# A spectral transformer block: keys and logits from the spectrum with F K F^T made on the chip, row norms as factors, first stage regrouped

**Trace summary.** How to read it: one execution, slowest core, us unless ns; L and a number is a source line. 1 busy time by engine, 2 the same in 40 slices (tenths; PEclk the granted TensorE clock), 3 DMA queues, 4 the chain that set the end, 5 groups by cost and what they waited for, 6 DMA issues and landing times. The chain is left out here.

```text
span 1548.7 us, 31360 instructions
## 1 busy us (share of the span) xinstructions
PE 1365.0 (88%) x9261; PEld 1191.6 (77%) x9261; DVE 1083.5 (70%) x2565; ACT 669.4 (43%) x1373; POOL 617.1 (40%) x1598
## 2 busy tenths in 40 slices
PE   4778777857999999999999999999999997399993
PEld 3666666747999999999999999999999986255551
DVE  1322222216899999999999999999999996377772
ACT  1222222122454554554544544545455443277772
POOL 2000000001365566555655665556556655302332
PEclk9789999897999999999999999999999999599997
DMA  9999999972211222212111221122112101100000
GB/s 374 428 427 430 428 427 429 427 268 90 70 70 71 69 79 73 70 69 81 71 68 69 76 74 69 68 81 69 68 69 79 59 30 42 37 1 12 10 4 5
DMA packets 58747, 210.57 MB, mean 136 GB/s; under 512 B 9413, under 2 KB 12177, under 8 KB 46289
## 3 DMA queue, kind: packets, MB, share of 16 engines
q1 hardware_dynamic: 47360, 172.29, 28.5%
q10 hardware_dynamic: 5200, 33.62, 5.4%
q0 software_dynamic: 6144, 4.14, 1.0%
HBM read 138.73 MB, written 73.07 MB: 137 GB/s over the span
## 5 line engine op out<-in xcount | busy, mean ns | idle before, releaser
L188 PE MATMUL s1b<-pg,cg 128*128 128x256 f32 x1024 | 248.7, 405 | 88.5 <-DVE cg L139 78.3
L188 PEld LDWEIGHTS s1b<-pg,cg 128*128 128x128 f32 x1024 | 206.3, 204 | 130.5 <-ACT stage L216 36.8
L428 PE MATMUL ps_kx<-xThi,Khi 128*128 128x256 f32 x1024 | 283.7, 277 | 4.0 <-DVE xTlo L680 4.0
L429 PE MATMUL ps_kx<-xTlo,Khi 128*128 128x256 f32 x1024 | 283.4, 277 | 0.0
L430 PE MATMUL ps_kx<-xThi,Klo 128*128 128x256 f32 x1024 | 283.4, 277 | 0.0
L139 DVE TENSOR_TENSOR cg<-xg,se 128x2048 f32<-128x2048 f32 x32 | 73.3, 2292 | 233.4 <-DMA pg<-in_pct_dram 226.0
L587 ACT ACTIVATE o<-h,sh,sc 128x512 f32<-128x512 f32 x128 | 97.5, 809 | 286.6 <-POOL sh L821 286.6
L428 PEld LDWEIGHTS ps_kx<-xThi,Khi 128*128 128x128 f32 x1024 | 193.2, 189 | 4.6 <-DVE xTlo L680 4.6
L429 PEld LDWEIGHTS ps_kx<-xTlo,Khi 128*128 128x128 f32 x1024 | 192.9, 188 | 0.0
L430 PEld LDWEIGHTS ps_kx<-xThi,Klo 128*128 128x128 f32 x1024 | 192.9, 188 | 0.0
L216 ACT COPY stage<-s1b 128x512 f32<-128x512 f32 x128 | 65.7, 598 | 234.3 <-PE s1b L188 234.3
(11 more groups left out here) (139 smaller groups left out, 3151.8 us busy)
## 6 DMA issues: line engine op xcount, KB each, us to landing
pg<-in_pct_dram SPq DMA_DIRECT2D x32, 2048.0 KB, 27.6
xg<-in_xs_dram SPq DMA_DIRECT2D x32, 1024.0 KB, 22.8
spec<-stage ACTq DMA_DIRECT2D x64, 512.0 KB, 8.5
xt<-spec SPq DMA_DIRECT2D x64, 512.0 KB, 3.6
out_dram<-o SPq DMA_DIRECT2D x64, 512.0 KB, 2.8
recs<-rec POOLq DMA_DIRECT2D x16, 160.0 KB, 16.5
recs<-rec,idx POOLq DMA_INDIRECT x128, 2.3
Kf<-in_K_dram SPq DMA_DIRECT2D x1, 1024.0 KB, 23.3
```

The lines of the kernel that those rows point to most:

```text
L188: last = nc.tensor.matmul(bank[(b % 2) * 4 + m // 2][:, m % 2, :], cg[:, b % 2, m * 2 + h, :], pg[:, b, m * 2 + h, :], start=(h == 0), sto ...
L428: nc.tensor.matmul(out_ap, whi, mhi, start=(j == 0), stop=False)
L429: nc.tensor.matmul(out_ap, whi, mlo, start=False, stop=False)
```

**Starting point.**

| what | value |
|---|---|
| time before, median of 3 | 1552.46 us (1550.82 to 1553.61) |
| the profiled execution: its time / its span | 1550.52 us / 1548.7 us |
| PE, PEld, DVE, ACT, POOL busy | 1365.0, 1191.6, 1083.5, 669.4, 617.1 us |
| 340 to 400 us, filling of the second stage | PE busy 42.23 us, granted clock 0.80 |
| 1290 to 1340 us, its emptying | PE busy 21.29 us, granted clock 0.75 |
| 1340 to 1549 us, third stage | PE busy 179.88 us |
| HBM over the span | 138.73 MB read, 73.07 MB written |

**Reference program.**

```python
# --- tokenizer: x (64,256,257,2) -> h (64,256,512)
coeff = jax.lax.complex(xi[..., 0], xi[..., 1]) * sqrt_eig.astype(jnp.complex64)
x = jnp.einsum('nlm,mlk->nkm', coeff, pct.astype(jnp.complex64))
h = jnp.fft.irfft(x, n=512, axis=-1, norm='forward')
# --- attention on x = layernorm(h), added to h
key = jnp.einsum('bsd,de->bse', x, K)
logits = jnp.tanh(jnp.einsum('bsd,btd->bst', key, x) + bias[0])
band = (lower[:, None] <= idx[None, :]) & (idx[None, :] < upper[:, None])
logits = (logits - 10000.0 * (1.0 - band.astype(logits.dtype))) * temperature
h = h + jnp.einsum('bst,btd->bsd', jax.nn.softmax(logits, axis=-1), x)
# --- h = h + x2 + (2 * one_hot of two digits, on the rows that a mask picks), x2 = layernorm(h);
# the digits come from 7 layers (160 wide, relu) on features decoded from x2
mask = (x_bd[..., MARK_AX] >= 0.5) & (x_bd[..., OP_MUL] >= 0.5)
```

**Change tried.**

- Stage 1: groups of 4 wave numbers instead of 8, a ring of 8, 4 sets of scaled tiles and PSUM banks instead of 2. Wave number 256 is loaded first and computed at the start, not at the end. `FT` (512x512, the inverse transform) is a new input; between groups 4 and 8 TensorE makes G = F K F^T in two products of 512x512x512 (float32), kept as `Ghi`/`Glo` in place of `Khi`/`Klo`.
- The emptying of the record list (16 DMAs) and the loads of the third stage's weights move from stage 1 to the start of stage 2; the weights' splitting into hi and lo moves to the start of stage 3.
- Stage 2: keys and logits take the spectrum itself as it lies in HBM (`xt` split into `sphi`/`splo`) with G, so `xn`, its 8 transposes on TensorE and `xThi`/`xTlo` go. Attention takes `hhi`/`hlo` of the raw `h`. The row factors 1/sigma come in later: along rows in the scale of tanh, along columns by a VectorE product `lsc` with a row `rrow` (1/sigma written to HBM and read back to all partitions), and in the scale of `pThi`/`pTlo`.
- Variances: ScalarE squares with a running sum replace `bn_stats`/`bn_aggr` of VectorE for both norms; no mean is subtracted. One VectorE operation (`tensor_tensor_reduce`) adds the band, scales and takes the extreme, in place of GpSimd's `lg` and VectorE's `lg`/`mx`; tanh and exp run in halves.
- Slot order on TensorE: keys(i), probs_T(i-1), rank(i-3), inverse DFT(i+1), logits(i), attend(i-1). The pipeline begins one slot later (-1 instead of -2).

```diff
-GM = 8
+GM = 4
 GROUPS = (MMAX - 1) // GM
-RING1 = 4
+RING1 = 8
+SETS = 4
+PARTS = GM // 2
...
+            def multiply(g, b, sets=SETS):
...
-                    for h in range(2):
-                        last = nc.tensor.matmul(bank[(b % 2) * 4 + m // 2][:, m % 2, :],
...
+                    last.then_inc(summed, 1)
+            pe.wait_ge(top_scaled, 1)
+            for h in range(2):
+                last = nc.tensor.matmul(bank[7][:, 1, :], c_top[:, h, :], p_top[:, h, :],
+                                        start=(h == 0), stop=(h == 1))
+            last.then_inc(top_summed, 1)
             for b in range(RING1):
-                multiply(b, b)
+                multiply(b, b, 3)
+                if b == 4:
+                    pe.wait_ge(const_loaded, 16 * (2 + len(others)))
+                    pe.wait_ge(top_kept, 1)
+                if b in (4, 5):
+                    for c in (2 * (b - 4), 2 * (b - 4) + 1):
+                        wait(pe, act_KF, c - 1)
+                        for d in range(CH):
+                            last = nc.tensor.matmul(side(c), Kf[:, d, c * P:(c + 1) * P], FT[:, d, :],
+                                                    start=(d == 0), stop=(d == CH - 1))
+                        last.then_inc(pe_KF, 1)
+                if b in (6, 7):
+                    for c in (2 * (b - 6), 2 * (b - 6) + 1):
+                        pe.wait_ge(act_KF, CH)
+                        wait(pe, dve_Glo, c - 1)
+                        for e in range(CH):
+                            last = nc.tensor.matmul(side(c), KF[:, e, c * P:(c + 1) * P], FT[:, e, :],
+                                                    start=(e == 0), stop=(e == CH - 1))
+                        last.then_inc(pe_G, 1)
+            pe.wait_ge(dve_Glo, CH)
...
             for b in range(RING1):
...
+                copy_out(b, b, 3)
+                if b in (4, 5):
+                    for c in (2 * (b - 4), 2 * (b - 4) + 1):
+                        act.wait_ge(pe_KF, c + 1)
+                        nc.scalar.copy(KF[:, c], side(c)).then_inc(act_KF, 1)
+                if b in (6, 7):
+                    for c in (2 * (b - 6), 2 * (b - 6) + 1):
+                        act.wait_ge(pe_G, c + 1)
+                        nc.scalar.copy(const.Ghi[:, c], side(c)).then_inc(act_Ghi, 1)
             with nc.scalar.Fori(RING1, GROUPS - RING1 + 1, RING1) as g0:
                 for b in range(RING1):
                     copy_out(g0 + b, b)
...
+            sp.wait_ge(const.rec_filled, 2)
+            empty = recs.rearrange("(p q r) w -> p q r w", p=P, r=8)
+            for q in range(NB * NLAT // (P * 8)):
+                sp.dma_start(empty[:, q], const.rec0[:, :, :]).then_inc(rec_emptied, 16)
+            for dst, src in ffn_consts:
+                sp.dma_start(dst, src).then_inc(ffn_loaded, 16)
...
-                    sp.wait_ge(pe_dft, (i + 2) * 2 + 2)
-                    load(i + 6, (k + 2) % 4)
+                if has(i):
+                    sp.wait_ge(pool_rstd1, i + 1)
+                    sp.dma_start(rs[i].rearrange("(p t) -> p t", p=P), rstd1[:, k, :]).then_inc(rs_written, 16)
+                    wait(sp, dve_scaled, i - 1)
+                    sp.wait_ge(rs_written, i * 16 + 16)
+                    sp.dma_start(rrow[:, k % 2], rs[i].unsqueeze(0).to_broadcast([P, NLAT])).then_inc(rrow_loaded[k % 2], 16)
+                if has(i) and has(i + 4):
+                    sp.wait_ge(pe_dft, i * 2 + 2)
+                    sp.wait_ge(act_sphi, i + 1)
+                    sp.wait_ge(dve_splo, i + 1)
+                    load(i + 4, k)
...
-                pe.wait_ge(dve_xTlo, i * 2 + 2)
-                pe.wait_ge(act_xThi, i * 2 + 2)
+                pe.wait_ge(act_sphi, i + 1)
+                pe.wait_ge(dve_splo, i + 1)
...
-                        last = product3(ps_kx[b][:, (e % 2) * NLAT:(e % 2 + 1) * NLAT],
-                                        [(Khi[:, d, e * P:(e + 1) * P], Klo[:, d, e * P:(e + 1) * P],
-                                          xThi[:, k % 2, d, :], xTlo[:, k % 2, d, :]) for d in range(CH)])
+                        last = product3(ps_k[b][:, (e % 2) * NLAT:(e % 2 + 1) * NLAT],
+                                        [(Ghi[:, d, e * P:(e + 1) * P], Glo[:, d, e * P:(e + 1) * P],
+                                          sphi[:, k % 2, d, :], splo[:, k % 2, d, :]) for d in range(CH)])
...
                 for t in range(TILES):
                     wait(pe, dve_h2, (n - 1) * 2 + t + 1)
                     product3(ps_av[t][:, :],
                              [(pThi[:, s, t * P:(t + 1) * P], pTlo[:, s, t * P:(t + 1) * P],
...
             def slot(i, k, has):
                 if has(i):
                     keys(i, k)
+                if has(i - 1):
+                    probs_T(i - 1)
                 if has(i - 3):
                     rank(i - 3, (k + 1) % 4)
...
                 if has(i + 1):
-                    x_T(i + 1, (k + 1) % 4)
+                    inverse_dft(i + 1, (k + 1) % 4)
+                if has(i):
+                    logits(i, k)
                 if has(i - 1):
                     attend(i - 1, (k + 3) % 4)
-                if has(i):
-                    logits(i, k)
...
+                    wait(act, pe_pT, n)
+                    wait(act, dve_rsum, n - 1)
                     for t in range(TILES):
-                        nc.scalar.activation(pr[:, t, :], lg[:, t, :], ACT.Exp, bias=nmx[:, t:t + 1],
-                                             accum_out=ssum[:, (k + 1) % 2, t:t + 1]).then_inc(act_exp, 1)
+                        act.wait_ge(dve_min, n * 2 + t + 1)
+                        nc.scalar.activation(pr[:, t, :], lg[:, t, :], ACT.Exp, bias=nmx[:, r2, t:t + 1], scale=-1.0,
+                                             accum_out=ssum[:, r2, t:t + 1]).then_inc(act_exp, 1)
+                if has(i - 2):
+                    n, r2 = i - 2, k % 2
+                    wait(act, pool_rstd2, n - 1)
+                    wait(act, act_var2, n * 2)
+                    for t in range(TILES):
+                        act.wait_ge(dve_h2, n * 2 + t + 1)
+                        nc.scalar.activation(squares[:, 1, t], h2[:, r2, t], ACT.Square, scale=1.0 / math.sqrt(NLON),
+                                             accum_out=var2[:, r2, t:t + 1]).then_inc(act_var2, 1)
                 if has(i):
...
+                    act.wait_ge(pe_key, i * 2 + 1)
+                    wait(act, pe_logit, i)
+                    nc.scalar.copy(keyhi[:, 0:2, :].rearrange("p e w -> p (e w)"), ps_k[0][:, :]).then_inc(act_keyhi, 1)
+                if has(i + 1):
+                    n, k1 = i + 1, (k + 1) % 4
+                    act.wait_ge(x_loaded[k1], n * 4 + (16 - 4 * k1))
+                    wait(act, pe_logit, n - 1)
+                    nc.scalar.copy(sphi[:, k1 % 2], xt[:, k1]).then_inc(act_sphi, 1)
+                if has(i):
+                    act.wait_ge(pe_key, i * 2 + 2)
...
+                if has(i - 1):
+                    n = i - 1
+                    act.wait_ge(pe_pT, n + 1)
+                    wait(act, pe_av, n * 2)
+                    for s in range(TILES):
+                        nc.scalar.activation(pThi[:, s, :], ps_pT[:, s, :], ACT.Copy,
+                                             scale=rstd1[:, (k + 3) % 4, s:s + 1]).then_inc(act_pThi, 1)
                 if has(i - 3):
                     n = i - 3
                     act.wait_ge(pe_rank, n + 1)
                     wait(act, pool_idx, (n - 1) * 3)
                     nc.scalar.copy(pos[:, (k + 1) % 2, :], ps_l[:, 0, 0:3]).then_inc(act_pos, 1)
...
-                    n = i + 2
...
                         wait(act, dve_eo, (n - 1) * 4 + 2 * t + 2)
                         nc.scalar.copy(od[:, t, :], ps_dft[t][:, HALF:NLON]).then_inc(act_od, 1)
...
+                    act.wait_ge(dve_h, i * 3 + 3)
+                    wait(act, pe_av, (i - 1) * 2)
+                    nc.scalar.copy(hhi[:, k % 2], h[:, k]).then_inc(act_hhi, 1)
                 if has(i - 2):
...
                         nc.scalar.activation(o[:, k % 2, t], h2[:, k % 2, t], ACT.Identity,
                                              bias=sh2[:, k % 2, t:t + 1],
                                              scale=sc2[:, k % 2, t:t + 1]).then_inc(act_out, 1)
+                if has(i + 1):
+                    n, k1 = i + 1, (k + 1) % 4
+                    act.wait_ge(dve_h, n * 3 + 3)
+                    wait(act, pool_rstd1, n - 1)
+                    wait(act, act_var1, n * 2)
+                    for t in range(TILES):
+                        nc.scalar.activation(squares[:, 0, t], h[:, k1, t], ACT.Square, scale=1.0 / math.sqrt(NLON),
+                                             accum_out=var1[:, k1 % 2, t:t + 1]).then_inc(act_var1, 1)
+                if has(i):
+                    act.wait_ge(dve_scaled, i + 1)
+                    wait(act, dve_min, i * 2)
+                    act.wait_ge(pool_rstd1, i + 1)
```

(131 more changed lines are left out.)

488 lines of the change are left out of this document (201 added, 287 removed).

**Outcome.** Run time went down by 4.4%.

The kernel after takes 1484.49 us, against 1552.79 us of the kernel before: the ratio is 0.9562, with a 95% interval of 0.9544 to 0.9581. That is 68 us less, where 32 us less was forecast. Both times are medians of four executions; the 1552.46 us ahead of the prediction is the median of three of the kernel before.

A forecast was written before the change was run, and what follows sets the result against it. The prediction took the loop between ScalarE and VectorE, 14.5 us an image against TensorE's 14.0, to bound the second stage after the change. From 1552 us it took 20 us there and 12 us in stage 1: 1520 us, range 1474 to 1568.

The forecast's parts named there:

- That TensorE bounds the steady stretch, and its transposes come off it: Second stage: TensorE, busy 785.91 of 800 us, decides at 14.81 us an image; eight transposes of xn spanning 0.80 us go.
- VectorE's 13.7 us of work an image: Second stage before the change: VectorE's work an image beside ScalarE's 7.4 us; the change takes about 1.9 us net off it.
- TensorE's floor falls to about 14.0 us: Second stage: without the transposes, 0.80 us an image, TensorE's floor falls from 14.81 to about 14.0 us.
- the ring of ScalarE and VectorE takes 14.5 us: Second stage: fixed-order handing back and forth, VectorE 11.7 us busy, 2.8 us idle, leaves 0.3 us saved an image, about 20 us.
- four squares at 0.99 us: Second stage, ScalarE: gains four squares of 512 columns with sums, each near 0.8 plus 0.19 us.
- one cast of 1.1 us less: Second stage, ScalarE: loses one cast near 1.1 us, leaving about 12 us of work an image in all.
- The rival in which this ring takes 15.3 us: Second stage: ScalarE-VectorE loop at 15.3 instead of 14.5 us loses 32 us, about 1573 us; chance of slower 0.21.
- stage 1 gives back 12 us and making G costs little: First stage: deferring 3 MB of transfers, smaller groups and the early top row give back 12 us; G costs little of it.
- the shorter filling and the later splitting of the weights cancel: Ends of the second stage: its shorter filling and the later weight splitting about cancel, so no net term.

**Why the direction was right and the size was not.**

**The main cause.** Before the change the second stage ran at 14.75 us an image because of a closed ring of GpSimd and ScalarE: the shift of the second norm, the store's activation, tanh, GpSimd's band addition, the negated maximum, the exponential, the casts of the keys, `pos`, the index, two indirect DMAs, and the next norm. TensorE's queue of 14.59 us stood right behind it. The change opened the ring and took 0.83 us off the queue, which gave 13.76 us an image. From the first to the last image that is 63.7 us, of 64.4 us by which the profiled spans differ (the timed medians differ by 68.3 us). Shown by runs: with six of eight transposes left out of the kernel before, it took 1552.98 us, no change; with only the band addition and the maximum moved from GpSimd to VectorE, 1541.41 us; with both, 1505.04 us. Eight transposes put back into the kernel after made it 1534.62 us, 50 us more.

**That TensorE bounds the steady stretch, and its transposes come off it.** Right for the kernel after, wrong for the kernel before, where the transposes alone were worth nothing. That their time came out at all rested on a part of the change to which the prediction gave no share, the band addition taken off GpSimd; in this the prediction was lucky. A busy time of 785.91 in 800 us looked full. Pipelined matmuls of 0.28 us start every 0.11 to 0.12 us, so short waits hide under their lengths: in one slot the last product of the keys starts at 707.85 us and the next matmul at 708.41, 0.56 us later, of which the profile shows 0.29 us as idle. The Trainium skill says in "Perfetto Trace Analysis", section "Identifying the Most-Contended Engine", that matmul busy time is not a good measure of how near TensorE is to its limit, and points to the busy share of the weight loads among others. In this case neither was exact. With the band addition moved, where the queue had no gap, the weight loads were busy 769.68 us of 800, against 747.60 us before: by them 3% were free, by matmul busy time 1.8%, and the runs found 1.1% (14.75 to 14.59 us).

**VectorE's 13.7 us of work an image, read beside TensorE's.** VectorE looked loaded, but with 1.6 us less of its work an image the kernel before took 1553.17 us; its wait for GpSimd grew by as many microseconds as its work fell. The row that told of the ring was there: ScalarE, the least busy of the three, waited for GpSimd's `sh` 4.4 us an image, and GpSimd, but for a single wait, waited for nobody but ScalarE.

**That TensorE's floor falls to about 14.0 us.** It fell to 13.76 us. The forecast took 0.80 us off 14.81 us, a period that was not TensorE's and was itself 0.06 us too long; the queue without gaps was 14.59 us with the transposes, by the run with the band addition moved.

**That the ring of ScalarE and VectorE takes 14.5 us and is longer than TensorE's queue.** This is the step that failed and halved the forecast: it left 0.3 us an image, 20 us in all, where 0.99 us an image came, 63.7 us in all. With a third of the products of the keys left out, where TensorE no longer limits, that ring took 13.49 us: VectorE 11.0 us of work and 2.4 us idle (573.14 of 700 us busy), where the forecast had 11.7 and 2.8 us. ScalarE's work was put at about 12 us and measured 626.37 / 58.1 = 10.8 us in the kernel after. The terms named for it do not give 12 us: 7.4 us, four squares at 0.99 us, and one cast of 1.1 us less make 10.3 us. Three things were wrong in them. A square with its sum takes 0.62 us from start to start, while the forecast added two lengths that overlap, so four of them were priced 1.5 us too high. No cast of this size is lost: `sphi` and `hhi` stand where `xnhi` and `xThi` stood. And tanh and `pThi` in halves, which cost about 0.4 and 0.25 us more, were left out. With these corrected the terms make 10.5 us. The rival in which this ring takes 15.3 us and the kernel gets slower falls by the same run. The form of the argument was sound, and the margin thin: had the ring been 0.3 us longer, the gain would have begun to shrink.

**That stage 1 gives back 12 us and making G costs little.** Wrong in sign: 9.3 us more, a miss of 21 us in two parts. With G made by a quarter of its matmuls the kernel took 1472.76 us, 11.7 us less, so making G costs about as much as was forecast as gain. It was put where the ring of loads depends on TensorE, and the DMA share fell to 0.87 and 0.69 for 20 us each. The other part is that the smaller groups and the moved transfers gave about 2 us instead of 12 (with the short G, stage 2 began at 344.4 us; six kernels with the first stage of the kernel before began it at 346.0 to 347.5 us). The traces show two things that ate into it: from 200 to 320 us the smaller groups moved 422 GB/s and the larger 428, and in the first 60 us 380 GB/s against 393, so the start was no quicker. No run takes these apart.

**That the shorter filling and the later splitting of the weights cancel.** They did not: the filling is 9.1 us shorter, and stage 3 did not get longer (209.6 us against 210.0). That the filling is shorter because keys no longer wait for a first norm follows from the order of the work; no run shows it. It is luck that the 9.3 us lost in stage 1 and the 9.1 us won in the filling cancel.

**What to carry to other kernels.**

- Before pricing work off the busiest engine, look for a ring: two engines whose waits name only each other. An engine that is busy half of the time (ScalarE, 399.91 of 800 us) can set the period through the order of its instructions, and then work taken off the others is worth nothing until the ring is opened.
- Limits that stand within 1% of each other have to be moved together: here one part of the change alone gave 11 us, the other alone 0, the two together 47 us.
- One-time products inside a transfer-bound stage cost what they stop the transfers for, not their share of an engine's idle time.

**What the runs showed of the hardware that was not expected.**

- Products of 128x256 in fp32r, those of the keys, start 0.120 us apart where TensorE's queue is full (48 of them in 5.76 us, with the band addition moved) and 0.1134 us apart in the kernel before, where a wait follows them; the logits' products of the same kernel lie 0.120 us apart. The total of the starts is therefore no exact floor: adding them up gave 14.3 us, the full queue took 14.59 us. Why the spacing differs was not tried.
- ScalarE's square of 128x512 with a running sum shows as 0.63 us, and the reading of the sum as 0.19 us, but they overlap with each other and with what follows: from start to start it is 0.62 us together. The store's activation of the same size, with a bias and a scale for each row and no sum, takes 0.71 us from start to start (two of them from 702.08 to 703.50 us in the kernel before). What a group of instructions costs its engine is read from the distance between starts on ScalarE too, not from the sum of its lengths.
